# A transformer block with routed experts on one core: reordering the end of the attention stage, and moving the first expert loads into it

## The chip, the cores and the metric

The kernel runs on one core of one Trainium2 chip. The metric is the device time of one execution, in microseconds (us); lower is better. The engines are named as in the profile: PE is the tensor engine (PEld its weight loads), DVE the vector engine, ACT the scalar engine, POOL the GpSimd engine, SP the sync engine, which here only issues DMAs (SPq in the rows).

## The reference

Eight images of 512 tokens, with one class token each (8 x 513 = 4104 rows of 256 numbers), go through one block:

```
h = einsum('bhid,oi,od->bho', x, weighted_sum, weight)        # token embedding
h = concatenate([cls_tok, h], axis=1)
h = h + attention(layernorm(h))          # 16 x 16: each token attends over its own heads
h = h + experts(layernorm(h))

# experts(z): 8 experts, the two best for each row
probs   = softmax(z @ W_router); weights, idx = top_k(probs, 2), normalized
hidden  = silu(z @ W_gate[e] + b_gate[e]) * (z @ W_up[e] + b_up[e])
out     = sum over the row's two experts of weight * (hidden @ W_out[e] + b_out[e])
```

## The kernel before

The program has three stages, each a block of its own in which every engine runs its own list of instructions in the order in which the code writes it, and waits on semaphores. A stage begins when all engines have ended the one before.

**Attention stage** (`attend_stage`). The 33 tiles of tokens (32 of 128 rows, and tile 32, the class tile `CLS`, with 8 rows) go through a software pipeline: iteration `i` runs from -1 to `LAST + 1` = 18, and in one iteration each engine does a different step for different tiles. Up to iteration 16 there are scores, exponents and values to work on beside everything else. Iteration 17 (`LAST`) and iteration 18 are the tail. What they hold:

- Iteration 17: second norm, router matmul (`route`) and top-2 (`route(g)` on DVE) of tiles 26 and 27. With them group 6 (tiles 24 to 27) is complete; a group is four tiles, that is one image, and group 8 is the class tile. Then the last output projections: for tiles 28 to 31 and 32, `transpose_att` on PE into one PSUM bank (`T2_BANK`, bank 6), `copy_attt` on ACT, `project` on PE into `KY_BANK`, `residual` on DVE (it adds the bank to `h`, and takes the statistics), `root2` on POOL (1/sqrt of the variance). The rows that `transpose_att` reads come back from HBM: `store_att(7)`, then `load_rows(7)` on SP's queue.
- The ranking of a group (`ranking` on PE, a product of the 0/1 masks with a triangle of ones; `slots_of` on DVE) gives each routed row its place in `routed`, a buffer in HBM with a region for each expert. `scatter(g)` on POOL then writes the rows there, by 8 indirect DMAs for a group of four tiles and 2 for the class tile.
- Iteration 18: second norm, router and top-2 of tiles 28 to 32, that is groups 7 and 8. The rows to be scattered are made in `zx`, a ring of 8 tiles: `row_high` on ACT, `row_low` on DVE, `row_copy` on ACT. Tile 32 has the place of tile 24 in that ring, so `row_high(32)` waits until group 6 has been scattered. ACT does `row_high` for all five tiles, then `copy_z2t` (what the router matmuls read) for all five.
- POOL calls `root2` for all tiles of iteration 17 before it scatters group 6, and groups 7 and 8 after that:

```
for g in routed_in(LAST) + routed_in(LAST + 1):
    scatter(g)
```

- SP writes rows of padding behind each expert's region once the counts are known (8 DMAs, each after a register load from `pad_at`), and DVE works out `step_tab`: for each of the 40 tiles of 256 routed rows its expert and its place.

**Expert stage** (`expert_stage`). For each tile: load of 256 routed rows (`zg`), transposes on PE, copy on ACT (`zt`), 48 gate/up matmuls, SiLU on ACT, product on DVE, 16 down matmuls, scaling, and an indirect DMA by POOL to `expert_out`. The weights of expert 0 to 7 (`gu` of 1024 KB and `down` of 512 KB each) are loaded by SP behind the row loads of the first 8 tiles; `bd` follows the first pair.

**Combine stage** (`combine_stage`). Reads `expert_out`, adds the two parts to `h`, stores the result.

In the tiles' names of the rows below, buffer numbers are left out: `bank` is any PSUM bank, `z` is z2, `mask`, `rl` and `slot` are as in the code.

Of the kernel before, what the change touches and what calls it, by code (L numbers as in the profile page):

```python
# [17 lines left out]
P = 128  # L18
# [32 lines left out]
VN, RN = 48, 96  # L51
VCOLS = KA * HD + 2 * VN
# [120 lines left out]
def vit_block(nc, x_t, cls, tok_w, tok_ws, w_qkv, b_qkv, w_o, b_o, w_router, w_gu, b_gate, b_up,  # L173
              w_down, b_down, ident, upper, table, steps, out):
    with ExitStack() as ctx:
        ctx.enter_context(nc.allow_low_precision("fp16 halves of fp32 values; masks of zeros and ones"))

        def sb(name, shape, dt=F32):
# [19 lines left out]
            banks=banks,  # L198
        )
        kept["consts"] = ((kept["tab"][:], table), (kept["steps_in"][:], steps), (kept["bu"][:], b_up), (kept["bg"][:], b_gate))  # L200
        attend_stage(nc, banks, kept, x_t, cls, tok_w, tok_ws, w_qkv, b_qkv, w_o, b_o, w_router, w_gu, h, att_dram,
                     vd, gu_split, routed, ident, upper)
# [4 lines left out]
def attend_stage(nc, banks, kept, x_t, cls, tok_w, tok_ws, w_qkv, b_qkv, w_o, b_o, w_router, w_gu, h, att_dram,  # L207
                 vd, gu_split, routed, ident, upper):
# [8 lines left out]
    with ExitStack() as ctx:  # L217
# [6 lines left out]
        xs = sb("xs", [P, XR, XC * P])  # L224
        wtok = sb("wtok", [P, XC, C])
# [23 lines left out]
        qs1 = sb("qs1", [P, P, KB], F16)  # L249
        ks1 = sb("ks1", [P, P, KB], F16)  # L250
        qst = sb("qst", [P, 2, KB, P], F16)
        kst = sb("kst", [P, 2, KB, P], F16)
        nmx = sb("nmx", [P, KA])
        mxs = sb("mxs", [KA, 2, P], F16)
        prob = sb("prob", [P, PR, BLK, P])
# [3 lines left out]
        att = sb("att", [P, 2, KB, TPB, HD])  # L259
        att_c = sb("att_c", [P, HD])  # L260
        rows = sb("rows", [P, 2, TPB, C])
# [28 lines left out]
        gu_in = sb("gu_in", [P, GU])  # L290
        gu16 = sb("gu16", [P, 2, GU], F16)
# [44 lines left out]
        dve_link = sem("dve_link")  # L336

        t2_order = {}
        for i in range(-2, LAST + 2):
            for n in z2_tiles(i):  # L340
# [14 lines left out]
        def _(sp):  # L355
# [89 lines left out]
            for i in range(-2, LAST + 2):  # L445
# [35 lines left out]
            for e in range(E):  # L481
                row = sp.value_load(pad_at[0:1, e:e + 1], min_val=e * REG, max_val=e * REG + NTOK)
                load(routed[bass.ds(row, TR), :].rearrange("(p t) r -> p t r", t=RT), pad_rows[:, :, :], padded)
            sp.wait_ge(padded, 16 * (E + 1))
            sp.wait_ge(gu_stored, 16 * E)

        @block.gpsimd
        def _(pool):
# [65 lines left out]
            for s in range(2):  # L554
                pool.wait_ge(scattered[s], 16 * TOPK * (TPB * (B // 2) + (1 - s)))

        @block.scalar
        def _(act):
            def copy_z2t(n):
# [4 lines left out]
                act.activation(z2t[:, n % 2, :, 0:r], T2_BANK[:, 0:KC * P].rearrange("p (k t) -> p k t", k=KC)[:, :, 0:r], ACT.Copy).then_inc(t2_copied, 1)  # L564

            def copy_attt(n):
# [3 lines left out]
                act.activation(attt[:, n % 2, :, 0:r], T2_BANK[:, 0:KC * P].rearrange("p (k t) -> p k t", k=KC)[:, :, 0:r], ACT.Copy).then_inc(t2_copied, 1)  # L570
# [53 lines left out]
            for i in range(-1, LAST + 2):  # L624
# [11 lines left out]
                for n in z2s:  # L636
                    row_high(n)
                for n in z2s:
                    copy_z2t(n)
                for n in ahead[0:1]:  # L640
                    copy_h(n)
                for g in routed_in(i):
                    router_exp(g)
                if not full:
# [6 lines left out]
                    for n in z2s:  # L651
# [13 lines left out]
        def _(pe):  # L665
            def transpose_z2(n):
                r = rows_in(n)
                pe.wait_ge(z2_done, n + 1)
                wait(pe, t2_copied, t2_order["z2", n])
                for c in range(KC):  # L670
                    last = pe.transpose(T2_BANK[:, c * P:c * P + r], z2[0:r, n % ZR, c * P:(c + 1) * P], id32[0:r, 0:r])
                last.then_inc(t2_done, 1)

            def transpose_att(n):
# [8 lines left out]
                wait(pe, t2_copied, t2_order["att", n])  # L683
                for c in range(KC):
                    last = pe.transpose(T2_BANK[:, c * P:c * P + r], src[:, c * P:(c + 1) * P], id32[0:r, 0:r])
# [144 lines left out]
            for i in range(-1, LAST + 2):  # L830
# [11 lines left out]
                full = len(todo) == NB  # L842
                for m in range(2):
# [46 lines left out]
                for unit in units_of(z2s) if i > LAST else []:  # L890
                    for n in unit:
                        transpose_z2(n)
                    route(unit, y_before, k_now)
# [640 lines left out]
```

## Time and profile before

| | us |
|---|---|
| median of 3 runs | 1075.75 (1074.08 to 1078.0) |
| profiled execution, its time | 1078.84 |
| profiled execution, its span | 1076.6 |
| PE busy | 883.2 (82% of the span) |
| DVE busy | 534.1 (50%) |
| ACT busy | 366.5 (34%) |
| POOL busy | 207.1 (19%) |
| mean granted TensorE clock | 0.906 of full speed |

The time contains the span, which the profiler saw, and a little more around it. Busy shares are means over three stages. In the span's 40 slices of 26.9 us, PE is busy for nine tenths or so in most, but for six, three, one and five tenths in the four slices from 565 us on: there the attention stage ends, and the expert stage begins.

### The profile page before, as it was taken

The page shows a single profiled execution, that of the slowest core. Times are in us where ns is not written, and L with a number is a line of the kernel's source. Part 1 is how long each engine was busy: PE and PEld are TensorE (multiplying, and loading weights), DVE is VectorE, ACT ScalarE, POOL GpSimd, SP SyncE. Part 2 cuts the span into 40 slices and gives each one's busy share as a digit, 9 for nine tenths or more (in the row PEclk, how much of TensorE's full clock was granted, in tenths as well). Part 3 has the DMA queues.
Part 4 walks back from the last instruction along what each step waited for, and adds up shares of the span by engine and source line. Part 5 has one row for each costly group of instructions (what it writes and reads, how often), then busy time and mean ns, then how long its engine had stood idle before and what let it go on. Part 6 is the DMA issues. An engine that isn't in the chain of part 4 may idle for free. (4 is left out here: it accounts for less than half of the span.)

```text
span 1076.6 us, 20838 instructions
## 1 busy us (share of the span) xinstructions
PE 883.2 (82%) x6430; PEld 728.1 (68%) x6431; DVE 534.1 (50%) x1285; ACT 366.5 (34%) x695; POOL 207.1 (19%) x303
## 2 busy tenths in 40 slices
PE   1889899898989989898866315999999999999920
PEld 0667777786777777676755214888888888888810
DVE  5376756767767677676533241233233333332326
ACT  0123334334333343334221112444444444444400
POOL 2010001131413103141031430222222222121210
PEclk9889999999999999999656556999999999999965
DMA  5545463544636345362411137541111111111029
GB/s 168 137 104 173 105 184 86 141 137 115 205 99 205 75 126 172 97 184 49 106 41 49 40 119 302 207 151 59 52 49 59 59 49 51 56 55 59 14 102 367
DMA packets 143542, 123.97 MB, mean 115 GB/s; under 512 B 82968, under 2 KB 118079, under 8 KB 140272
## 3 DMA queue, kind: packets, MB, share of 16 engines
q1 hardware_dynamic: 132256, 101.97, 32.5%
q0 software_dynamic: 6976, 16.89, 4.5%
q10 hardware_dynamic: 4240, 4.20, 1.1%
q8 instruction: 41, 0.67, 0.3%
q14 instruction: 29, 0.24, 0.1%
HBM read 68.72 MB, written 42.58 MB: 103 GB/s over the span
## 5 line engine op out<-in xcount | busy, mean ns | idle before, releaser
L1373 DVE SCALAR_TENSOR_TENSOR hid<-bank,bu,sg 128x256 f32<-128x256 f32 x160 | 77.4, 484 | 217.9 <-ACT sg L1331 216.9
L1395 PE MATMUL bank<-zt,gu 128*128 128x256 f16 x640 | 175.3, 274 | 3.4 <-DMA down<-in_w_down 3.4
L1396 PE MATMUL bank<-zt,gu 128*128 128x256 f16 x640 | 175.3, 274 | 0.0
L1397 PE MATMUL bank<-zt,gu 128*128 128x256 f16 x640 | 175.3, 274 | 0.0
L1406 PE MATMUL bank<-down,hid 128*128 x640 | 159.9, 383 | 0.0
L1331 ACT ACTIVATE sg<-bank,bg,inv_scale 128x256 f32<-128x256 f32 x160 | 90.3, 564 | 178.6 <-PE bank L1397 150.2
L750 PE MATMUL bank<-vb,prob 128*128 128x96 f32 x1026 | 141.7, 291 | 0.5 <-ACT prob L596 0.5
L1310 POOL DMA_INDIRECT expert_out<-yw,zg x80 | 78.8, 985 | 309.8 <-ACT yw L1339 297.6
L750 PEld LDWEIGHTS bank<-vb,prob 128*128 128x128 f32 x1026 | 133.5, 204 | 7.0 <-issue 1.4
L785 PE MATMUL bank<-wtok,xs 128*128 128x256 f32 x512 | 124.1, 383 | 0.0
L1406 PEld LDWEIGHTS bank<-down,hid 128*128 128x128 f32 x640 | 112.2, 190 | 11.3
L785 PEld LDWEIGHTS bank<-wtok,xs 128*128 128x128 f32 x512 | 92.6, 190 | 12.7
L596 ACT ACTIVATE prob<-bank,att_scale 128x512 f32<-128x512 f32 (+1 forms) x129 | 81.4, 682 | 43.0 <-PE bank L706 43.0
L959 DVE TENSOR_REDUCE nmx<-bank 128x4 f32<-128x512 f32 (+1 forms) x129 | 82.7, 682 | 25.6 <-PE bank L706 25.2
L513 POOL DMA_INDIRECT routed<-zx,slot x66 | 66.2, 1003 | 41.8 <-issue 22.9
L1396 PEld LDWEIGHTS bank<-zt,gu 128*128 x640 | 62.9, 98 | 15.2
L1395 PEld LDWEIGHTS bank<-zt,gu 128*128 x640 | 62.9, 98 | 13.8 <-issue 5.1
L1397 PEld LDWEIGHTS bank<-zt,gu 128*128 x640 | 63.0, 98 | 7.5
L1363 DVE SCALAR_TENSOR_TENSOR ye<-bank,inv_scale,bd 128x256 f32<-128x256 f32 x80 | 35.0, 480 | 62.1 <-PE bank L1406 62.1
L1346 ACT ACTIVATE zt<-bank 128x1024 f16<-128x1024 f16 x40 | 41.0, 1024 | 50.2 <-PE bank L1428 50.2
L996 DVE TENSOR_TENSOR h<-bank,h 128x256 f32<-128x256 f32 (+1 forms) x33 | 14.0, 424 | 85.7 <-PE bank L797 85.7
L494 POOL TENSOR_SCALAR rstd<-mv 128x1 f32<-128x1 f32 x33 | 7.4, 225 | 233.1 <-DVE mv L938 226.4
(164 smaller groups left out, 1106.1 us busy)
## 6 DMA issues: line engine op xcount, KB each, us to landing
xs<-in_x_t SPq DMA_DIRECT2D x32, 512.0 KB, 7.6
zg<-routed SPq DMA_DIRECT2D x40, 258.0 KB, 2.7
gu_in<-in_w_gu SPq DMA_DIRECT2D x8, 1024.0 KB, 7.2
gu_halves<-gu SPq DMA_DIRECT2D x8, 1024.0 KB, 5.3
gu<-gu_halves SPq DMA_DIRECT2D x8, 1024.0 KB, 5.3
eo<-expert_out SPq DMA_DIRECT2D x8, 1024.0 KB, 13.8
qs<-hl SPq DMA_DIRECT2D x102, 64.0 KB
ks<-hl SPq DMA_DIRECT2D x102, 64.0 KB
```

Of the source, the lines that this page charges most:

```text
L513: pool.indirect_dma_start(out=routed[:, :], out_offset=bass.IndirectOffsetOnAxis(ap=slot[0:r, g % 2, t, k:k + 1], axis=0), in_=zx[0:r, s0 ...
L596: act.activation(prob[:, x % PR, :, :].rearrange("p j m -> p (j m)")[:, 0:cols], L_BANK[x % 2][:, 0:cols], ACT.Exp, scale=att_scale[:, :]) ...
L750: last = pe.matmul(dst, prob[:, x % PR, j, :], pair, start=True, stop=True)
L785: last = pe.matmul(H_BANK[:, 0:C], xs[:, n % XR, c * P:(c + 1) * P], wtok[:, c, :], start=c == 0, stop=c == XC - 1)
L959: dve.tensor_reduce(nmx[:, at_:at_ + blocks], L_BANK[x % 2][:, 0:blocks * P].rearrange("p (j m) -> p j m", j=blocks), AX.X, ALU.max, negat ...
L1310: pool.indirect_dma_start(out=expert_out[:, :], out_offset=bass.IndirectOffsetOnAxis(ap=zg[:, s, t, ROW - 1:ROW].bitcast(U32), axis=0), in ...
L1331: act.activation(sg[:, c, :], GU_BANK[c][:, 0:TR], ACT.Silu, scale=inv_scale[:, bass.ds(e, 1)], bias=bg[:, bass.ds(e * MC + c, 1)]).then_i ...
L1373: dve.scalar_tensor_tensor(hid[:, s % 2, c, :], GU_BANK[c][:, TR:2 * TR], bu[:, bass.ds(e * MC + c, 1)], sg[:, c, :], ALU.add, ALU.mult).t ...
L1395: pe.matmul(dst, hi, z_hi, start=k == 0, stop=False)
L1396: pe.matmul(dst, hi, z_lo, start=False, stop=False)
L1397: last = pe.matmul(dst, lo, z_hi, start=False, stop=k == KC - 1)
L1406: last = pe.matmul(Y_BANK[t][:, 0:C], hid[:, s % 2, c, t * P:(t + 1) * P], down[:, bass.ds(e * (MC * C) + c * C, C)], start=c == 0, stop=c ...
```

## The change

- PE and DVE, iteration 17: `ranking(6)` and `slots_of(6)` stand ahead of the projections and residuals of tiles 28 to 32, where they stood behind them.
- PE, iterations 17 and 18: transposes go to banks 6 and 2 (`QV_BANK`) in turn, and the transposes of the next tile stand ahead of the projection (or router matmul) of this one.
- ACT, iteration 18: `copy_z2t` of tiles 28 to 32 stands ahead of `row_high(32)`; the row copies of tiles 28 and 29 stand between the `copy_z2t`. DVE: `row_low(32)` stands behind the copies of the router's results, and still ahead of the top-2 of groups 7 and 8.
- The expert stage's buffers `gu`, `down`, `zg` exist from the start, and most large buffers of the attention stage now lie within them (so `xs`, `prob`, `qst` are called `gu` in rows of the changed kernel, `rows` and `att` are called `down`).
- SP: `gu` of experts 0 and 1 is loaded in iteration 16, `down` of both in iteration 17 between `load_rows(7)` and the class rows' load; the first two loads of routed rows stand at the end of the attention stage, and SP, not POOL, waits for the scatters there.
- POOL's own wait for its scatters at the stage's end is gone.

```diff
+        def t2_half(kind, n):
+            k = t2_order[kind, n] - tail
+            return (QV_BANK if k > 0 and k % 2 else T2_BANK)[:, 0:KC * P]
+
+        def t2_free(kind, n):
+
+            k = t2_order[kind, n]
+            return k - 1 if k > tail else k
...
+                if i == LAST - 1:
+                    sp.wait_ge(tok_done, NT - 1)
+                    for e in range(EARLY):
+                        sp.wait_ge(gu_stored, 16 * (e + 1))
+                        sp.dma_start(gu[:, e * 2 * GU:(e + 1) * 2 * GU], gu_split[e]).then_inc(weights_in[e], 16)
                 if i == LAST:
+                    sp.wait_ge(gu_stored, 16 * E)
+                    for e in range(EARLY):
+                        load(down[:, e * 2 * MC * C:(e + 1) * 2 * MC * C].bitcast(F32), w_down[:, e * MC * C:(e + 1) * MC * C], weights_in[e])
                     for s in range(2):
                         sp.wait_ge(att_stored[s], 16 * (B // 2))
...
+            sp.wait_ge(q_ordered, NG)
+            sp.wait_ge(k_ordered, NG)
+            sp.wait_ge(steps_ready, 2)
             sp.wait_ge(padded, 16 * (E + 1))
-            sp.wait_ge(gu_stored, 16 * E)
+            for s in range(2):
+                sp.wait_ge(scattered[s], 16 * TOPK * (TPB * (B // 2) + (1 - s)))
+            for s in range(2):
+                row = sp.value_load(step_tab[0:1, NJ + s:NJ + s + 1], min_val=0, max_val=E * REG)
+                load(zg_tiles[:, s, :, :], routed[bass.ds(row, TR), :].rearrange("(p t) r -> p t r", t=RT), loaded[s])
...
             for g in routed_in(LAST) + routed_in(LAST + 1):
                 scatter(g)
-            for s in range(2):
-                pool.wait_ge(scattered[s], 16 * TOPK * (TPB * (B // 2) + (1 - s)))
...
-                for n in z2s:
+                for n in z2s[0:TPB]:
                     row_high(n)
-                for n in z2s:
+                for n in z2s[0:2]:
                     copy_z2t(n)
+                for n in z2s[2:TPB]:
+                    copy_z2t(n)
+                    row_copy(n - 2)
+                for n in z2s[TPB:]:
+                    copy_z2t(n)
+                    row_high(n)
...
-                    for n in z2s:
+                    for n in z2s[-3:] if i > LAST else z2s:
                         row_copy(n)
...
-                    for n in atts:
+                    for g in routed_in(i):
+                        ranking(g)
+                    for n in atts[0:1]:
                         transpose_att(n)
+                    for k, n in enumerate(atts):
+                        for n_ in atts[k + 1:k + 2]:
+                            transpose_att(n_)
                         project(n, k_now, rl_now)
...
-                    for g in routed_in(i):
-                        ranking(g)
...
-                for n in z2s:
+                for n in z2s[0:TPB]:
                     row_low(n)
                 for unit in units_of(z2s):
                     copy_rl(unit)
+                for n in z2s[TPB:]:
+                    row_low(n)
...
                 if not full:
+                    for g in routed_in(i) if i <= LAST else []:
+                        slots_of(g)
                     for n in atts:
                         residual(n)
```

PE's list in iteration 17, before: L671 are the transposes for the router and L810 the router matmuls of tiles 26 and 27, L685 is `transpose_att`, L795 and L797 are `project`, L819 to L824 the ranking.

```order
L810 MATMUL bank<-wr,z2t 128x128 x4
L685 MATMUL bank<-id,rows 128x128 x2
L795 MATMUL bank<-bo_parts,ones 128x256
L797 MATMUL bank<-wo,attt 128x256 x2
...
L685 MATMUL bank<-id,rows_c 128x8 x2
L795 MATMUL bank<-bo_parts,ones 8x256
L797 MATMUL bank<-wo,attt 8x256 x2
L819 MATMUL bank<-mask,upper 128x128
L821 MATMUL bank<-mask,ones 128x120
```

The same place in the changed kernel (L863 router, L872 to L877 ranking, L738 `transpose_att`, L848 and L850 `project`):

```order
L863 MATMUL bank<-wr,z2t 128x128 x4
L872 MATMUL bank<-mask,upper 128x128
L874 MATMUL bank<-mask,ones 128x120
L874 MATMUL bank<-mask,ones 128x112
L874 MATMUL bank<-mask,ones 128x104
L877 MATMUL bank<-mask,ones 128x96 x4
L738 MATMUL bank<-id,down 128x128 x4
L848 MATMUL bank<-bo_parts,ones 128x256
L850 MATMUL bank<-wo,attt 128x256 x2
L738 MATMUL bank<-id,down 128x128 x2
L848 MATMUL bank<-bo_parts,ones 128x256
```

The ranking moved from behind the last projection to ahead of the first transpose, and two tiles are transposed before the first projection.

ACT's list in iteration 18, before: L604 is `row_high`, L564 `copy_z2t`, L615 the exponent of the router's top values, L609 `row_copy`; the row with 8x256 is tile 32.

```order
L604 ACTIVATE zx<-z 128x256 x4
L604 ACTIVATE zx<-z 8x256
L564 ACTIVATE z2t<-bank 128x256 x4
L564 ACTIVATE z2t<-bank 128x2x8
L615 ACTIVATE ex<-below 128x32
L615 ACTIVATE ex<-below 8x8
L609 ACTIVATE zx<-zx 128x512 x4
L609 ACTIVATE zx<-zx 8x512
```

In the changed kernel (L651 is `row_high`, L611 `copy_z2t`, L662 the exponent, L656 `row_copy`):

```order
L651 ACTIVATE zx<-z 128x256 x4
L611 ACTIVATE z2t<-bank 128x256 x3
L656 ACTIVATE zx<-zx 128x512
L611 ACTIVATE z2t<-bank 128x256
L656 ACTIVATE zx<-zx 128x512
L611 ACTIVATE z2t<-bank 128x2x8
L651 ACTIVATE zx<-z 8x256
L662 ACTIVATE ex<-below 128x32
L662 ACTIVATE ex<-below 8x8
L656 ACTIVATE zx<-zx 128x512 x2
L656 ACTIVATE zx<-zx 8x512
```

`row_high(32)` moved behind the five copies for the router, and two of the four large row copies moved ahead of the exponents.

SP's list around the change of stage, before, from the last write of padding on:

```order
L357 DMA routed<-pad_rows 128x516
L217 UNCONDITIONAL_BRANCH
L1278 UNCONDITIONAL_BRANCH
L1293 TENSOR_LOAD step_tab
L1293 ISA x2
L1295 ISA
L1295 DMA zg<-routed 128x516
L1281 DMA gu<-gu_halves 128x4096
L1282 DMA down<-in_w_down 128x1024
L1284 DMA bd<-in_b_down 128x2048
```

In the changed kernel, where L224 and L1346 are the branches between the stages:

```order
L391 DMA routed<-pad_rows 128x516
L533 TENSOR_LOAD step_tab
L533 ISA x2
L391 ISA
L391 DMA zg<-routed 128x516
L533 TENSOR_LOAD step_tab
L533 ISA x2
L391 ISA
L391 DMA zg<-routed 128x516
L224 UNCONDITIONAL_BRANCH
L1346 UNCONDITIONAL_BRANCH
L1353 DMA bd<-in_b_down 128x2048
```

Two table reads and two row loads moved ahead of the branches; of the first expert's loads only `bd` is left behind them.

## Rows read from the trace of the kernel before

**Rows 1.** Busy by stretch: PE, PEld, DVE, ACT, POOL; PE's clock, DMA share, GB/s
```profile
580.00:600.00 20.00, 14.76 (x43) 8.17 (x43) 6.94 (x28) 2.75 (x7) 3.15 (x8) 0.50 0.10 33
```

**Rows 2.** Timeline of iteration 17: start us, us, engine and line, [idle before <-releaser]
```profile
580.56 0.19 DVE L1041 TENSOR_TENSOR mask<-mask 128x32 bf16<-128x32 f32 x1
...
582.42 0.69 PE L685 MATMUL bank<-id,rows 128*128 128x128 f32 x2 [3.76 <-DMA rows<-att_dram]
583.63 0.37 PE L795 MATMUL bank<-bo_parts,ones 3*128 3x256 bf16 x1 [0.52 <-issue]
...
586.95 0.37 PE L795 MATMUL bank<-bo_parts,ones 3*128 3x256 bf16 x1 [0.52 <-ACT attt L570]
587.24 2.08 PE L797 MATMUL bank<-wo,attt 128*128 128x256 f32 x4
...
589.36 0.42 DVE L996 TENSOR_TENSOR h<-bank,h 128x256 f32<-128x256 f32 x1 [2.22 <-PE bank L797]
...
596.67 0.37 PE L795 MATMUL bank<-bo_parts,ones 3*8 3x256 bf16 x1 [0.41 <-ACT attt L570]
```

**Rows 3.** Timeline of iteration 18, from the last root to the second scatter
```profile
600.33 0.56 POOL L504 TENSOR_TENSOR rstd<-rstd,half 8x1 f32<-8x1 f32 x1
...
601.63 1.24 POOL L513 DMA_INDIRECT routed<-zx,slot  x1 [0.74 <-issue]
...
611.36 0.96 POOL L513 DMA_INDIRECT routed<-zx,slot  x1 [0.30 <-issue]
613.93 0.41 ACT L604 ACTIVATE zx<-z 8x256 f16<-8x256 f32 x1 [11.24 <-DMA routed<-zx,slot]
...
614.38 0.41 DVE L1015 SCALAR_TENSOR_TENSOR zx<-z,zx 8x256 f16<-8x256 f32 x1 [10.49 <-ACT zx L604]
...
623.88 0.35 DVE L1027 MAX8 top<-rl 128x8 f32<-128x8 f32 x4
...
628.26 2.69 ACT L609 ACTIVATE zx<-zx 128x512 f16<-128x512 f16 x5
...
631.23 0.96 POOL L513 DMA_INDIRECT routed<-zx,slot  x1 [18.92 <-ACT zx L609]
```

**Rows 4.** Timeline from the padding to the first expert matmul
```profile
631.80 9.22 SPq L357 DMA_DIRECT2D routed<-pad_rows  x8
...
642.96 0.86 POOL L513 DMA_INDIRECT routed<-zx,slot  x1 [0.30 <-issue]
651.61 0.37 SPq L1295 DMA_DIRECT2D zg<-routed  x1
...
652.97 0.43 SPq L1284 DMA_DIRECT2D bd<-in_b_down  x1
654.16 0.35 SPq L1295 DMA_DIRECT2D zg<-routed  x1
...
654.37 1.03 PE L1428 MATMUL bank<-id,zg 128*128 128x128 f16 x8 [25.02 <-DMA zg<-routed]
...
655.44 1.02 ACT L1346 ACTIVATE zt<-bank 128x1024 f16<-128x1024 f16 x1 [24.49 <-PE bank L1428]
...
658.81 0.39 PE L1395 MATMUL bank<-zt,gu 128*128 128x256 f16 x1 [3.42 <-DMA down<-in_w_down]
```

**Rows 5.** Timelines of POOL and SP at the end of the expert stage
```profile
1031.42 0.98 POOL L1310 DMA_INDIRECT expert_out<-yw,zg  x1 [0.31 <-issue]
...
1040.58 14.66 SPq L1457 DMA_DIRECT2D eo<-expert_out  x8
```

**Rows 6.** The page, costliest groups: line, engine, operation, tiles, count | busy us, mean ns | idle
```profile
L1310 POOL DMA_INDIRECT expert_out<-yw,zg x80 | 78.8, 985 | 309.8 <-ACT yw L1339 297.6
...
L513 POOL DMA_INDIRECT routed<-zx,slot x66 | 66.2, 1003 | 41.8 <-issue 22.9
```

**Rows 7.** Busy time by stretch, as in Rows 1, for two stretches of solid PE work
```profile
555.00:570.00 15.00, 15.00 (x75) 13.35 (x75) 1.03 (x3) 4.00 (x9) 0.79 (x2) 0.50 0.00 0
...
662.00:663.00 1.00, 1.00 (x8) 0.79 (x7) 0.00 (x0) 0.99 (x2) 0.00 (x0) 0.70 1.04 442
```

More of the change, by code:

```diff
@@ L222, in sem, with within @@
             return ctx.enter_context(nc.semaphore(name))
-        xs = sb("xs", [P, XR, XC * P])
-        wtok = sb("wtok", [P, XC, C])
+        place = {}
+        def within(whole, shape, dt=F32):
+            cols = 2 if dt == F32 else 1
+            for size in shape[1:]:
+                cols *= size
+            at_ = place.get(whole.name, 0)
+            place[whole.name] = at_ + cols
+            part = whole[0:shape[0], at_:at_ + cols]
+            part = part.bitcast(F32) if dt == F32 else part
+            names = "abc"[:len(shape) - 1]
+            return part.rearrange(f"p ({' '.join(names)}) -> p {' '.join(names)}", **dict(zip(names, shape[1:])))
+        gu, down, zg = kept["gu"], kept["down"], kept["zg"]
+        xs = within(gu, [P, XR, XC * P])
+        wtok = within(gu, [P, XC, C])
         wqk = sb("wqk", [P, KC, 2, 2, P])
@@ L258, in attend_stage @@
         rc = sb("rc", [P, 2, KB])
-        att = sb("att", [P, 2, KB, TPB, HD])
+        att = within(down, [P, 2 * KB, TPB * HD]).rearrange("p (a b) (c d) -> p a b c d", a=2, c=TPB)
         att_c = sb("att_c", [P, HD])
-        rows = sb("rows", [P, 2, TPB, C])
+        rows = within(down, [P, 2, TPB * C]).rearrange("p a (b c) -> p a b c", b=TPB)
         rows_c = sb("rows_c", [B, C])
@@ L288, in attend_stage @@
         target = sb("target", [P, TPB, TOPK])
-        gu_in = sb("gu_in", [P, GU])
-        gu16 = sb("gu16", [P, 2, GU], F16)
+        gu_in = within(down, [P, 1, GU])[:, 0, :]
+        gu16 = within(gu, [P, 2, GU], F16)
         gmax = sb("gmax", [P, 5])
@@ L889, in _ @@
                     tokens(n, 4, XC)
-                for unit in units_of(z2s) if i > LAST else []:
-                    for n in unit:
+                if i > LAST:
+                    units = units_of(z2s)
+                    for n in units[0]:
                         transpose_z2(n)
-                    route(unit, y_before, k_now)
+                    for k, unit in enumerate(units):
+                        later = units[k + 1] if k + 1 < len(units) else []
+                        for n in later[0:1]:
+                            transpose_z2(n)
+                        route(unit, y_before, k_now)
+                        for n in later[1:2]:
+                            transpose_z2(n)
                 rl_now = max(0, i - 3)
@@ L1204, in _ @@
                         residual(n)
-                for g in routed_in(i) if i <= LAST else []:
-                    slots_of(g)
+                    for g in routed_in(i):
+                        slots_of(g)
                 if todo:
@@ L1262, in expert_stage @@
         yw = sb("yw", [P, 2, RT, C])
[L1263 to L1264 removed]
+        loaded, weights_in = kept["loaded"], kept["weights_in"]
         bd_in = sem("bd_in")
```

65 lines of the change are left out of this document (39 added, 26 removed).

## The prediction, made before the changed kernel had run

> **What bounds the kernel now.** I read the page's slices first, where PE is nearly full all along but in the few behind 565 us. Then busy time by stretch: from 580 to 600 us PE works 14.76 of 20 us at a granted clock of 0.50, which is 1.2 GHz [rows 1]. So this tail is a chain of waits between engines, and the timeline shows which. In iteration 17 the projections follow each other every 3.32 us (bias products at 583.63 and 586.95), starting when the last attention rows have landed from HBM, at 582.42 [rows 2]. In iteration 18 POOL starts to scatter group 6 at 601.63, right behind the class tile's root; ACT's `row_high(32)` waits for the last of those scatters until 613.93, and all of ACT's list stands behind it: the router copies, so PE's router matmuls, so DVE's top-2 of group 7, at 623.88. Only at 631.23 does POOL go on [rows 3]. Then come 10 scatters, the change of stage, the first row load at 651.61, PE's first transposes at 654.37, and the first expert matmul at 658.81, released by weights [rows 4]. From there PE is solid. What is worth counting is thus one number: when that first expert matmul can start. All behind it moves along with it, and up to iteration 16 the engines' lists are unchanged.
>
> **1. Ranking ahead of the projections: 0 us by itself.** The mask is ready at 580.56 + 0.19, the rows at 582.42 [rows 2], so the eight small ranking products fit into PE's wait. But `scatter(6)` still stands behind five `root2` on POOL, of which the last starts at 600.33 [rows 3]. That list is unchanged, and the scatter starts 0.74 us behind that root, as now. The ranking's worth is only what it takes out between the last projection and the roots, which wasn't on that path. If POOL could start at once, there would be 18 us to win; it can't.
>
> **2. Two banks: 1.3 us.** Now a tile costs transpose, copy, projection in series. In the new order the copy is hidden; what remains is the loop through the one projection bank: bias and projection from 586.95 to 587.24 + 2.08 = 589.32, residual 589.36 to 589.78, some 0.1 to wake PE: 2.93 instead of 3.32 [rows 2]. Three full steps save 0.39 each, the last (to 596.67) about 0.15, and the second transpose ahead of the first projection costs under 0.1: 1.3 in sum. From below 0.8, if the third transpose (0.69) ends later than the residual; from above 1.6. The same step has a risk from SP: 1 MB of `down` now stands right behind `load_rows(7)` in the queue. The row load at 651.61 had more than that behind it and still released PE after 2.76 us [rows 4], so I take 0, and 1.2 us of delay as the other end. The class rows, behind that 1 MB, are needed some 10 us later.
>
> **3. Router work ahead of `row_high(32)`: 9.1 us.** PE, ACT and DVE now do the copies and router matmuls of all five tiles while group 6 is being scattered. Even if that takes the 9.95 us from 613.93 to 623.88 [rows 3], it runs from about 600 to 610 and is done before the landing at 612.6. DVE's list, though, has `row_low(32)` ahead of the top-2, and that waits for ACT, which waits for the scatters: the gate stays, only what stands behind it shrinks. From the landing to the top-2 it is now 623.88 - 613.93 = 9.95 us. After, it is `row_high` and `row_low` alone, 614.38 + 0.41 - 613.93 = 0.86 [rows 3]. Saved 9.1. The late one is still the landing, by 1.3 us earlier than 613.93. Then the top-2 starts at about 613.5 instead of 623.88.
>
> **4. Two of four row copies done early: 1.1 us.** Scattering group 7 waits for four copies, each 2.69 / 5 = 0.54, begun at 628.26 behind the class tile's exponent [rows 3]. With two left it starts 1.1 earlier: 11.5 in all, at 619.7, and its last issue ends at 632.3 instead of 642.96 + 0.86 = 643.82 [rows 4].
>
> **5. The change of stage and the early loads: 7.2 us.** From that last issue to the first expert matmul it is now 658.81 - 643.82 = 14.99 us. I take it apart. The landing takes 613.93 - (611.36 + 0.96) = 1.61 [rows 3]. SP's read of the step table takes 654.16 - (652.97 + 0.43) = 0.76. To the row load at 651.61 it is 7.79, so 5.4 remain for closing the stage [rows 4]. At the next change of stage, where no table is read, it is 1040.58 - 1032.40 = 8.18, less a landing 6.6 [rows 5]. The first stage had 66 indirect DMAs, the second 80 [rows 6]: 0.082 us each in both. That looks like work that POOL does for each of its scatters at a stage's end, not like a fixed hand-over. POOL no longer waits for the landing, so I let it start at its last issue: the next stage opens at 632.3 + 5.4 = 637.7. SP meanwhile: scatters landed at 633.9; padding begins about 8 us behind the top-2, at 621.4, takes 9.22 [rows 4] and some 3 to land, 633.6; two table reads and issues of 0.76 + 0.35 end at 636.1. Those are hidden by POOL's 5.4, with 1.6 us to spare; were POOL quick, SP would set the opening at 636.1. The rows, 2.76 after the first issue, are there at 637.5. The weights of experts 0 and 1 are long there, so the first matmul waits only for PE's transposes and ACT's copy: 655.44 + 1.02 - 654.37 = 2.1, and 0.2 of waking. In sum 5.4 + 2.3 = 7.7 to 7.8 against 14.99. If closing begins only at the landing, 1.6 less is won; if SP sets it, 1.6 more. The 2 MB of `gu` in iteration 16 go at about 551 us, when SP has nothing queued behind and the DMA share is 0.00 from 555 on [rows 7]; its cover gone, it would delay the attention rows by some 5 us.
>
> **Sum:** 1.3 + 9.1 + 1.1 + 7.2 = 18.7 us. The profiled execution took 1078.84 with a span of 1076.6, so it would be 1060.1 with a span of 1057.9. The median of the runs shown is 3.1 below that execution: 1057.
>
> **Rivals.**
>
> - *A second wait at the opening* (chance 0.10): the stage closes later than POOL's 5.4, because closing begins at the landing and something else, such as the 1 MB `bd` load that DVE needs, comes late. For it: two closings are all that I have. Price up to 4 us: 1061.
> - *PE's clock comes back in the projections* (0.08): PE's gaps there shrink from 5.2 of 20 us to under 1. At 2.4 GHz a projection's 2.08 would be about half, so four steps win 1 us each: 1053. Against it: PE was solid from 555 to 570 us, with the clock at 0.50 throughout [rows 7].
> - *The clock comes back later in the expert stage* (0.08). Now PE starts there at 658.81, and the clock is between its two levels at 662 to 663 [rows 7], some 4 us later; at 555 to 570 it took over 15. Twelve more microseconds at 1.2 GHz do six microseconds' work: 1063.
> - *Slower than before* (0.03): the same mechanism, longer. Each us at 1.2 GHz loses half a us, so it decides from 37 us on that nothing is won, and at some 50 us the time is 1080. No stretch of this trace comes near that with PE full. The Trainium skill (TensorE: Matmul & The Clock Gate, on the caveats of the HAM trace) says that the gate has been seen stuck at a reduced rate for more than 50 us; by that sentence this rival would come true if it fell on the expert stage's start, and the trace here shows about 16 us at most with PE full.
> - *The early loads and the new layout don't do what they say* (0.05): only steps 2 to 4 hold and the opening keeps its 14.99: 11.5 won, 1064. Shared storage could also lengthen iterations 0 to 16, by 1.3 us each before all is lost; the lists and shapes are the same, so I give that little (within the 0.03 above).
>
> One more rule was weighed for step 4. The first scatter of group 6 took 1.24, a later one 0.96 [rows 3]. The Trainium skill (DMA: Bandwidth & Descriptors, SWDGE vs HWDGE vs iDMA) has POOL write its descriptors to SBUF, where DVE can lock it out. By it the second batch would lose at most some 0.5 us beside DVE's step-table work, which also stands beside it now.
>
> **How the numbers follow.** The forecast holds with 0.66. Its own spread is 1.2 late rows, plus or minus 1.6 for closing, 0.5 for the bank loop, up to 1.7 for where the clock turns, and 2 for the runs themselves (1074.08 to 1078.0): 1053 to 1062. The two rivals above 1062 hold 0.13, the clock rival below reaches 1053 and less. I let the range go from 1052 to 1064. Within 0.3% (3.2 us), about what a measurement of this kernel can tell from no change, would need 15 us of 18.7 to vanish: 0.02. Slower 0.03, faster 0.95.
>
> **What the changed profile would show.** Step 1: ranking rows on PE between the router matmuls and 582, and still the first group-6 scatter right behind the class tile's root, at about 600.3. Step 2: bias products every 2.9 us. Step 3: router matmuls done before the landing, and DVE's first MAX8 of iteration 18 under 1 us behind `row_high(32)`, at about 613.5. Step 4: the second scatter batch from about 619.7. Step 5: transposes by about 638, the first L1465 matmul about 640.2, 7.8 us behind POOL's last issue. The prediction is wrong if the transposes wait for `zg`, if the opening stays 7 us or more behind the landing, or if the clock stays at 0.50 long after 644.

## The result, and the profile after

| | before | changed |
|---|---|---|
| median of 4 runs each, us | 1076.88 (1074.08 to 1078.33) | 1061.75 (1059.3 to 1062.26) |
| profiled execution, its time | 1078.84 | 1061.33 |
| profiled execution, its span | 1076.6 | 1059.3 |
| start of the first expert matmul | 658.81 | 641.52 |
| from there to the span's end | 417.8 | 417.8 |

The ratio is 0.9858, with a 95% interval of 0.9831 to 0.9885: 15.1 us faster, between 12 and 18. Two later sets of the same pair gave 0.9832 (0.9758 to 0.9906) and 0.9847 (0.98 to 0.9895), that is 18.1 and 16.5 us. The forecast was 18.7 less, with a range of 1052 to 1064. The ratios, and the medians of all tables, are of fast runs: one run of the kernel before in the last set, 1093.08 us, was slow and is left out.

The spans differ by 17.3, and so do the starts of the first expert matmul. One number carried the change, as the prediction had it. The page's slices (tenths of busy time), before and changed, show that the hole became shorter:

```profile
PE   1889899898989989898866315999999999999920
```

```profile
PE   0888999898998989989668708999999999999910
```

To compare the ends of two executions one needs a common start, since what comes before varies. I take the last attention normalization (the last RECIPROCAL on DVE), and call "the tail" what lies between its start and the first expert matmul. In the kernel before the tail began here (timeline: start us, us, engine and line), so it is 658.81 - 573.79 = 85.0 us, by [rows 4]:

```profile
573.79 0.25 DVE L982 RECIPROCAL rc<-bank 128x16 f32<-128x16 f32 x1
```

The changed kernel's timeline of iteration 17, which answers to [rows 2]:

```profile
576.04 0.25 DVE L1047 RECIPROCAL rc<-bank 128x16 f32<-128x16 f32 x1
...
581.75 0.23 PE L872 MATMUL bank<-mask,upper 128*128 128x128 bf16 x1 [2.15 <-DVE mask L1106]
...
584.02 1.12 PE L738 MATMUL bank<-id,down 128*128 128x128 f32 x4 [1.73 <-DMA down<-att_dram]
...
585.24 0.36 PE L848 MATMUL bank<-bo_parts,ones 3*128 3x256 bf16 x1
...
587.64 0.42 DVE L1061 TENSOR_TENSOR h<-bank,h 128x256 f32<-128x256 f32 x1 [3.79 <-PE bank L850]
...
588.32 0.37 PE L848 MATMUL bank<-bo_parts,ones 3*128 3x256 bf16 x1 [0.29 <-DVE h L1061]
...
597.58 0.37 PE L848 MATMUL bank<-bo_parts,ones 3*8 3x256 bf16 x1 [0.71 <-DVE h L1061]
```

The ranking fits into PE's wait for the rows, behind the mask. The projections' releaser changed from ACT's copy to DVE's residual, which is the loop through the one bank; it takes 3.08 us, not 2.93. Iteration 18, answering to [rows 3]:

```profile
601.39 0.63 POOL L553 TENSOR_TENSOR rstd<-rstd,half 8x1 f32<-8x1 f32 x1
...
602.21 1.09 POOL L562 DMA_INDIRECT routed<-zx,slot  x1 [0.19 <-issue]
...
610.29 0.15 DVE L1085 COPY rl<-bank 8x8 f32<-8x8 f32 x1 [1.19 <-PE bank L863]
...
611.38 0.96 POOL L562 DMA_INDIRECT routed<-zx,slot  x1 [0.30 <-issue]
613.90 0.41 ACT L651 ACTIVATE zx<-z 8x256 f16<-8x256 f32 x1 [4.73 <-DMA routed<-zx,slot]
...
614.69 0.35 DVE L1092 MAX8 top<-rl 128x8 f32<-128x8 f32 x4
...
619.07 1.65 ACT L656 ACTIVATE zx<-zx 128x512 f16<-128x512 f16 x3
...
621.00 0.96 POOL L562 DMA_INDIRECT routed<-zx,slot  x1 [8.66 <-ACT zx L656]
```

The router's last result is there at 610.29, and everything waits for the landing at 613.90: that gate stayed, and the top-2 stands 0.79 us behind it. The end of the stage, answering to [rows 4]:

```profile
622.68 9.22 SPq L391 DMA_DIRECT2D routed<-pad_rows  x8
...
632.59 0.86 POOL L562 DMA_INDIRECT routed<-zx,slot  x1 [0.31 <-issue]
635.80 1.49 SPq L391 DMA_DIRECT2D zg<-routed  x2
639.16 0.34 SPq L1353 DMA_DIRECT2D bd<-in_b_down  x1
639.21 1.01 PE L1498 MATMUL bank<-id,zg 128*128 128x128 f16 x8 [19.06 <-PEq L224]
...
641.52 0.39 PE L1465 MATMUL bank<-zt,gu 128*128 128x256 f16 x1 [1.31 <-ACT zt L1416]
```

PE's transposes are released by the stage's opening (L224), no longer by rows or weights.

Step by step through both tails, as differences of starts in the two profiles:

| from, to | before | changed | won | forecast |
|---|---|---|---|---|
| last normalization, first `transpose_att` | 8.63 | 7.98 | 0.65 | 0 |
| there, to the last bias product | 14.25 | 13.56 | 0.7 | 1.3 |
| there, to the first group-6 scatter | 4.96 | 4.63 | 0.3 | 0 |
| there, to `row_high(32)` (the landing) | 12.30 | 11.69 | 0.6 | 0 |
| there, to the top-2 of group 7 | 9.95 | 0.79 | 9.2 | 9.1 |
| there, to the first group-7 scatter | 7.35 | 6.31 | 1.0 | 1.1 |
| there, to the end of the last issue | 12.59 | 12.45 | 0.1 | 0 |
| there, to the first expert matmul | 14.99 | 8.07 | 6.9 | 7.2 |
| sum | 85.0 | 65.5 | 19.5 | 18.7 |

The tail is 19.5 us shorter, and the spans only 17.3, because it began 2.25 us later, at 576.04 instead of 573.79. Whether that belongs to the change had to be tested.

Two parts of the table were not forecast by size. The class tile's root and group 6's slots end together in the kernel before: the root at 600.33 + 0.56 = 600.89 [rows 3], the slots at 600.84, by this row of DVE:

```profile
600.67 0.17 DVE L1071 CAST slot<-slot_f 128x8 uint32<-128x8 f32 x1
```

So the scatter, which reads the slots, waited for both. And the engine that closes the stage can be seen: POOL's list for a stage ends with a DRAIN instruction. These are its rows in the kernel before, for the attention stage and the expert stage (count; least, median and most ns; start in us):

```profile
L217 POOLq DRAIN  x1: 5461/5461/5461, 645.2 to 645.2; - x1
...
L1247 POOLq DRAIN  x1: 6588/6588/6588, 1033.8 to 1033.8; - x1
```

### The profile page after: what moved, and what is told of

Same layout as the page of the kernel before. It is cut to its first block and busy times, and to the rows that moved or that the text cites. A ratio compares the mean times of both kernels' runs of the same rounds, so it can differ in the third digit from the quotient of the medians.

```text
span 1059.3 us, 20837 instructions
## 1 busy us (share of the span) xinstructions
PE 879.5 (83%) x6430; PEld 724.6 (68%) x6431; DVE 534.8 (50%) x1285; ACT 366.1 (35%) x695; POOL 206.9 (20%) x303
## 5 line engine op out<-in xcount | busy, mean ns | idle before, releaser
L803 PE MATMUL bank<-vb,gu 128*128 128x96 f32 x1026 | 138.1, 286 | 0.5 <-ACT gu L643 0.5
L803 PEld LDWEIGHTS bank<-vb,gu 128*128 128x128 f32 x1026 | 130.1, 200 | 7.0 <-issue 1.4
L838 PE MATMUL bank<-gu 128*128 128x256 f32 x512 | 124.9, 385 | 0.0
L838 PEld LDWEIGHTS bank<-gu 128*128 128x128 f32 x512 | 93.2, 191 | 12.8
L643 ACT ACTIVATE gu<-bank,att_scale 128x512 f32<-128x512 f32 (+1 forms) x129 | 81.4, 682 | 40.5 <-PE bank L759 40.5
L759 PE MATMUL bank<-gu 56*128 56x128 f16 (+1 forms) x1026 | 53.8, 227 | 44.1 <-DVE nmx L1024 23.8
L759 PEld LDWEIGHTS bank<-gu 56*128 56x128 f16 (+1 forms) x1026 | 30.5, 97 | 80.8 <-DVE nmx L1024 29.8
L1143 DVE COPY gu<-zg 128x2048 f16<-128x2048 f16 x34 | 67.1, 2016 | 0.0
```

The costliest lines, as they stand in the source:

```text
L643: act.activation(prob[:, x % PR, :, :].rearrange("p j m -> p (j m)")[:, 0:cols], L_BANK[x % 2][:, 0:cols], ACT.Exp, scale=att_scale[:, :]) ...
L759: last[tau] = pe.matmul(L_BANK[(x + tau) % 2][:, j * P:(j + 1) * P], left[r, s, k, :], right[r, s, k, :], start=True, stop=True)
L803: last = pe.matmul(dst, prob[:, x % PR, j, :], pair, start=True, stop=True)
L838: last = pe.matmul(H_BANK[:, 0:C], xs[:, n % XR, c * P:(c + 1) * P], wtok[:, c, :], start=c == 0, stop=c == XC - 1)
```

## The experiments

The table has all twelve runs: nine variants, the changed kernel twice more, and the kernel before once more. "Tail" is from each one's profile. In three profiles of the changed kernel it was 65.48, 65.46 and 65.53, and in two of the kernel before 85.0 and 84.8, so some tenths of a microsecond can be read there, where the times of one kernel on one chip lie 3 to 15 us apart. The ratios are not quotients of the medians beside them, and differ from those by up to 0.2%. The runs from `d_loads_back` to `g_scatter_early` were on another chip, without the changed kernel beside them.

| kernel | median, us | kernel before beside it | ratio (95%) | tail | tail against changed |
|---|---|---|---|---|---|
| after_again | 1059.49 | 1079.37 | 0.9832 (0.9758 to 0.9906) | 65.5 | 0 |
| after_third | 1060.92 | 1077.78 | 0.9847 (0.98 to 0.9895) | 65.5 | 0 |
| a_rank_back | 1065.44 | 1079.37 | 0.9885 (0.9817 to 0.9953) | 66.5 | +1.0 |
| b_one_bank | 1061.76 | 1079.37 | 0.985 (0.9784 to 0.9916) | 66.2 | +0.8 |
| c_high_first | 1066.76 | 1079.37 | 0.9891 (0.9824 to 0.9958) | 73.8 | +8.3 |
| d_loads_back | 1064.28 | 1078.29 | 0.9861 (0.9818 to 0.9904) | 71.9 | +6.4 |
| e_pool_waits | 1059.44 | 1078.29 | 0.981 (0.9763 to 0.9858) | 67.3 | +1.8 |
| f_twice | 1062.93 | 1078.29 | 0.9878 (0.9806 to 0.9949) | 68.1 | +2.6 |
| g_scatter_early | 1058.03 | 1078.29 | 0.9804 (0.976 to 0.9847) | 61.75 | -3.7 |
| g2_group7_first | 1050.6 | 1077.78 | 0.9766 (0.9719 to 0.9812) | 59.3 | -6.2 |
| h_only_router_order | 1063.51 | 1077.78 | 0.986 (0.9805 to 0.9915) | 74.3 | +8.8 |
| before_again | 1071.85, one run | 1077.78 | none | 84.8 | +19.3 |

### The same kernels again: is the late start the new layout?

> The changed kernel as it is, beside the others on the same chip. Both theories: 1061.8 us, within 2 us. It gives a second profile of attention iterations up to 16, whose end (store of the last attention rows) came 2.3 us later than before in the first profile. If that lateness is the new layout of the buffers, it is there again, by 2 us or more; if it is where the granted clock happened to be low, it moves by 1 us or more either way.

> The changed kernel a third time, for more rounds. If my reading of the first profiles holds (the tail, from the last attention normalization to the first expert matmul, is 19.5 us shorter, and what lies before it scatters by some us from one execution to the next, 572 to 579 us in eight profiles of this layout), the median of differences is 16 to 20 us, and the tail in its profile is 65.5 us within 0.2. If the new layout makes the iterations longer, the medians stay at 15 us or less.

> The kernel before, for a second profile of its iterations. The tail, from the last attention normalization to the first expert matmul, should be 85.0 us again within 0.3. What lies before it ended at 573.8 us in the first profile: if it moves by 1 us or more here, the difference of 2.3 us to the changed kernel's first profile says nothing on the layout.

The second profile of the kernel before has its last normalization, and its first expert matmul, 8 us sooner than the first:

```profile
565.79 0.25 DVE L982 RECIPROCAL rc<-bank 128x16 f32<-128x16 f32 x1
...
650.58 0.39 PE L1395 MATMUL bank<-zt,gu 128*128 128x256 f16 x1 [3.23 <-DMA down<-in_w_down]
```

The changed kernel's three stand at 576.04, 575.51 and 569.60; all eleven profiles of the new layout lie between 568.6 and 578.8, with a mean of 574.0. The three of the old layout are 573.8, 565.8 and 568.2 (`h`), a mean of 569.3. One kernel's profiles differ by 6 to 8 us there, so the 2.25 us of the first pair tell nothing by themselves. The means differ by 4.7; with three profiles on one side and a scatter of 3 to 4 us that is at the edge of chance.

The timed runs point the same way. Take from each kernel's mean time the tail of its own profile; what is left is longer with the new layout in all four sets of runs: by 4.2 us in the first pair, by 1.9 in the set with `after_again`, `a`, `b` and `c`, by 1.1 in that with `d` to `g`, and by 2.0 in the last (where `h` counts as old layout), each with a standard error of 1 to 2 us. So a cost of the new layout of some 1 to 4 us ahead of the tail is likely. It isn't shown: no run changed the layout alone, and kernels of one layout differ by as much (`a` has 4.4 us more outside its tail than `after_again`, and `h` 4.5 less than the kernel before beside it). The early loads don't seem to be its cause, as `d_loads_back`, without them, begins its tail at 574.65.

The granted clock from 0 to 565 us is 0.94 or 0.95 in early and in late profiles. From 100 to 200 us it is 0.90 in `g_scatter_early`, the latest of all, and 0.93 in `d_loads_back`, but 0.98 in the first profile of the kernel before and 1.00 in the eleven others; the ninth of the 33 normalizations starts at 190.0 us in `g_scatter_early` and at 179.2 to 185.5 in the others. So part of the variation goes along with the clock, and the rest wasn't explained.

### Undoing one part each

**a_rank_back**: ranking and slots of group 6 back behind the projections.

```diff
-                    for g in routed_in(i):
-                        ranking(g)
                     for n in atts[0:1]:
                         transpose_att(n)
...
                         values(i, b, x)
+                    for g in routed_in(i):
+                        ranking(g)
```

> The changed kernel with ranking(6) and slots_of(6) back behind the last projections and residuals. My theory, that POOL's scatter of group 6 is held by the last root and not by the ranking: the first scatter comes 0.3 to 1 us later, and the time goes up by 0.3 to 1 us. Rival, that the ranking's early place is what let the tail start sooner: 5 us or more.

Timeline of `a_rank_back`: the last root, and the first scatter.

```profile
603.74 0.56 POOL L553 TENSOR_TENSOR rstd<-rstd,half 8x1 f32<-8x1 f32 x1
605.03 1.24 POOL L562 DMA_INDIRECT routed<-zx,slot  x1 [0.74 <-issue]
```

The gap behind the root is 0.74 as in the kernel before, against 0.19 with the ranking early; the two first scatters take 1.24 and 1.55, against 1.09 and 1.14. The tail is 1.0 us longer. The rival's 5 us aren't in it: the root holds the scatter. The median is 3.7 to 6 above the changed kernel's, more than I expected. The profiled execution's tail began at 578.55, the second latest of all, but the three others are as long and have no profile. Only the 1.0 is shown to be the edit's; what made the rest stays open.

**b_one_bank**: `T2_BANK` alone, each transpose right ahead of its projection, and each pair of router transposes ahead of its `route`.

```diff
-            return (QV_BANK if k > 0 and k % 2 else T2_BANK)[:, 0:KC * P]
+            return T2_BANK[:, 0:KC * P]
...
-            return k - 1 if k > tail else k
+            return k
```

> The changed kernel with one bank for the transposes, each transpose right ahead of its projection as before. My theory: the bias products are 3.32 us apart again instead of 3.08, and the time goes up by 0.7 us (at most 1.3), since the router work of iteration 18 is hidden behind the scatters either way. Rival, that the second bank also carries iteration 18: 3 us or more, with the router's last result behind the landing of the scatters.

Timeline of `b_one_bank`, two of the five bias products:

```profile
585.36 0.37 PE L848 MATMUL bank<-bo_parts,ones 3*128 3x256 bf16 x1 [0.52 <-ACT attt L617]
588.67 0.37 PE L848 MATMUL bank<-bo_parts,ones 3*128 3x256 bf16 x1 [0.52 <-ACT attt L617]
```

3.32 us apart again, with ACT's copy as the releaser; 0.8 us in the tail, as expected. Iteration 18 stays hidden with one bank.

**c_high_first**: ACT's and DVE's order of iteration 18 as before.

```diff
-                for n in z2s[0:TPB]:
+                for n in z2s:
                     row_high(n)
...
-                for n in z2s[TPB:]:
-                    row_low(n)
```

> The changed kernel with ACT's and DVE's order of iteration 18 as before: row_high(32) ahead of the router copies, all row copies at the end. My theory: all router work stands behind the landing again, 9.2 us, and the four row copies behind the exponent cost 1.1 us more: 10.3 us slower, about 1072. Rival, that the early loads and two banks gave most of the gain: 5 us or less.

Timeline of `c_high_first` from the landing on:

```profile
610.09 0.41 ACT L651 ACTIVATE zx<-z 8x256 f16<-8x256 f32 x1 [11.42 <-DMA routed<-zx,slot]
...
617.75 0.35 DVE L1086 MAX8 top<-rl 128x8 f32<-128x8 f32 x4
...
625.10 0.96 POOL L562 DMA_INDIRECT routed<-zx,slot  x1 [16.80 <-ACT zx L656]
```

The top-2 is 7.66 us behind the landing, not 9.95. Where the router work is exposed, the second bank and the transposes' new order, which this kernel keeps, shorten it by 2.3 us; so undoing this part costs 6.9 + 1.0, and 8.3 in the tail, instead of my 10.3. The parts don't simply add up: the second bank is worth 0.8 with this step made, and, by an estimate from this stretch, about 3 without it.

**h_only_router_order**: the reverse, the kernel before with only this order changed.

> The kernel before with nothing but the new order of iteration 18 on ACT and DVE (row_high(32) and row_low(32) behind the router copies, two row copies early). My theory: the landing stays where it is, the top-2 follows it by 0.8 us instead of 9.95, the copies save 1.1: 10.2 us less than before, in the tail and in the time. Rival, that with one bank the router's chain of iteration 18 ends behind the landing: 7 us or less.

Its timeline, from the landing on:

```profile
608.18 0.41 ACT L604 ACTIVATE zx<-z 8x256 f16<-8x256 f32 x1 [2.84 <-DMA routed<-zx,slot]
...
608.97 0.35 DVE L1033 MAX8 top<-rl 128x8 f32<-128x8 f32 x4
...
615.28 0.95 POOL L513 DMA_INDIRECT routed<-zx,slot  x1 [8.66 <-ACT zx L609]
```

0.79 and 6.31, as in the changed kernel: 10.5 to 10.7 us in the tail from some lines moved. ACT still waits 2.84 us for the scatters, so with one bank, too, the router's copies are done before the landing.

**d_loads_back**: `gu`, `down` and the two row loads back in the expert stage.

```diff
-EARLY = 2
+EARLY = 0
...
-            for s in range(2):
-                row = sp.value_load(step_tab[0:1, NJ + s:NJ + s + 1], min_val=0, max_val=E * REG)
-                load(zg_tiles[:, s, :, :], routed[bass.ds(row, TR), :].rearrange("(p t) r -> p t r", t=RT), loaded[s])
```

> The changed kernel with all early loads back in the expert stage (rows of tiles 0 and 1, gu and down of experts 0 and 1); SP still waits for the scatters at the stage's end, POOL doesn't. My theory: the stage opens 5.7 us behind POOL's last issue as in the changed kernel, and from the opening to the first expert matmul it takes 8.0 us as before instead of 2.4: 5.6 us slower, 1067.4. Rival, that the loads are hidden behind the opening and only POOL's missing wait gained: 1 us or less.

Its timeline, from POOL's last issue on:

```profile
631.69 0.86 POOL L552 DMA_INDIRECT routed<-zx,slot  x1 [0.30 <-issue]
...
641.56 1.03 PE L1488 MATMUL bank<-id,zg 128*128 128x128 f16 x8 [22.21 <-DMA zg<-routed]
...
646.52 0.39 PE L1455 MATMUL bank<-zt,gu 128*128 128x256 f16 x1 [3.92 <-DMA down<-in_w_down]
```

From the last issue to the first matmul it is 13.97 us instead of 8.07, 5.9 more (forecast 5.6), with the old releasers back. The median, 1064.28, is 3 us below the 1067.4 expected, within the scatter of the times. The other 0.5 is at the tail's start: see the last section.

### What closes the stage

**e_pool_waits** puts POOL's wait back:

```diff
             for g in routed_in(LAST) + routed_in(LAST + 1):
                 scatter(g)
+            for s in range(2):
+                pool.wait_ge(scattered[s], 16 * TOPK * (TPB * (B // 2) + (1 - s)))
```

> The changed kernel with POOL's wait for its scatters put back at the end of its list, everything else as changed. My theory, that closing the stage is POOL's own work of 5.5 us and starts when POOL's list ends: the opening moves by the landing, 1.5 us, so 1.5 us slower. Rival, that closing starts with the landing whatever POOL's list says: 0 us.

Its timeline, POOL's last issue and PE's first transposes:

```profile
629.41 0.86 POOL L562 DMA_INDIRECT routed<-zx,slot  x1 [0.30 <-issue]
...
637.81 1.01 PE L1500 MATMUL bank<-id,zg 128*128 128x128 f16 x8 [20.75 <-PEq L224]
```

And its DRAIN, which starts when the last scatter has landed:

```profile
L224 POOLq DRAIN  x1: 5461/5461/5461, 632.1 to 632.1; - x1
```

In the changed kernel POOL's DRAIN starts at 625.6, while scatters are still being issued, and ends at 638.92, 5.47 us behind the end of the last issue.

**f_twice** does the scatters of groups 0 to 3 twice, in iterations in which POOL is idle (98 indirect DMAs instead of 66):

```diff
+                for g in routed_in(i - 1):
+                    if g < 4:
+                        scatter(g, again=True)
```

> The changed kernel with the scatters of groups 0 to 3 done twice (the same rows to the same places, the second time in the same iteration behind the roots, when POOL has time): 98 indirect DMAs in the stage instead of 66. Theory one, closing costs POOL 0.082 us for each indirect DMA of the stage: the stage opens 8.3 us behind the last issue instead of 5.7, 2.6 us slower. Theory two, closing is a fixed cost: 5.7 us again, no difference. The iterations themselves should not change by more than 1 us.

The same two rows of its timeline:

```profile
630.99 0.86 POOL L564 DMA_INDIRECT routed<-zx,slot  x1 [0.30 <-issue]
...
640.22 1.01 PE L1503 MATMUL bank<-id,zg 128*128 128x128 f16 x8 [21.56 <-PEq L224]
```

From the end of the last issue to PE's start it is 5.76 us in the changed kernel, 7.54 with POOL's wait (1.8 more), and 8.37 in `f_twice`: 2.61 more for 32 indirect DMAs that had landed in earlier iterations, 0.082 each. A fixed cost would have given 5.76. Theory one holds, in its size too. All but two of these DMAs write 128 rows each, so a cost for each DMA and a cost for each of its rows aren't told apart.

### One and two steps further

**g_scatter_early**: group 6 is scattered ahead of the last five roots, and its last two row copies come ahead of the attention copies.

```diff
+                if i == LAST:
+                    for g in routed_in(LAST):
+                        scatter(g)
                 for n in att_tiles(i):
                     root2(n)
```

> The changed kernel with one step more: the row copies of tiles 26 and 27 ahead of the attention copies on ACT, and the scatter of group 6 ahead of the last five roots on POOL. My theory: the scatter starts at about 584.5 and has landed by 596, so row_high(32) waits for nothing; DVE's top-2 then follows the router's last result (610.3) instead of the landing (613.9), 4.2 us sooner: 1057.6. Rival, that the roots, now behind the scatters, come late and hold the second norm: no gain or slower by up to 2 us.

Its timeline, where POOL begins group 6, and where DVE comes to group 7:

```profile
587.43 1.09 POOL L562 DMA_INDIRECT routed<-zx,slot  x1 [8.15 <-DVE slot L1141]
588.83 0.96 POOL L562 DMA_INDIRECT routed<-zx,slot  x1 [0.30 <-issue]
...
613.20 0.15 DVE L1090 COPY rl<-bank 8x8 f32<-8x8 f32 x1 [1.19 <-PE bank L868]
613.28 0.40 DVE L1085 SCALAR_TENSOR_TENSOR zx<-z,zx 8x256 f16<-8x256 f32 x1
613.61 0.35 DVE L1097 MAX8 top<-rl 128x8 f32<-128x8 f32 x4
```

Now the ranking's early place pays: the scatter follows the slots, and the gate is the router's last result. 3.7 us off the tail, 4.2 expected (`row_low(32)` stands between the result and the top-2). The roots hold nothing.

**g2_group7_first** adds group 7's top-2 ahead of the class tile's result, and the row copies ahead of `copy_z2t(32)`.

```diff
+                for n in z2s[2:TPB]:
+                    row_copy(n)
                 for n in z2s[TPB:]:
                     copy_z2t(n)
                     row_high(n)
```

> The kernel with the early scatter of group 6, and in iteration 18 all four large row copies ahead of the class tile's router copy on ACT, and group 7's top-2 and slots ahead of the class tile's results on DVE. My theory: the top-2 follows the router's second result instead of the third, 1.7 us sooner, and the scatter of group 7 waits for the slots, 4.8 us behind the top-2 instead of 6.3, so 3.2 us less than with the early scatter alone, a tail of 58.5 us, and a time of 7 us below the changed kernel's. Rival: SP's writes of padding, which still follow group 8's count, now end last and set the opening: half of that, a tail of 60 us or more.

Its timeline, from the router's second result to PE's transposes:

```profile
601.67 0.17 DVE L1092 COPY rl<-bank 128x16 f32<-128x16 f32 x1 [3.23 <-PE bank L870]
601.88 0.37 DVE L1099 MAX8 top<-rl 128x8 f32<-128x8 f32 x4
...
606.66 1.09 POOL L562 DMA_INDIRECT routed<-zx,slot  x1 [11.89 <-DVE slot L1143]
...
622.89 1.49 SPq L391 DMA_DIRECT2D zg<-routed  x2
...
625.54 1.03 PE L1508 MATMUL bank<-id,zg 128*128 128x128 f16 x8 [17.77 <-DMA zg<-routed]
```

The top-2 follows the second result, and the scatter the slots, 4.78 us behind: 3.1 us sooner, as expected. But PE's transposes now wait for rows, since the padding ends last and the row loads stand behind it; 0.8 is given back, and the tail is 59.3 instead of 58.5. The median is 1050.6, 27 us below the kernel before (25 by the ratio) and 10 below the changed kernel on the same chip, of which the tail explains 6.2. This kernel beats both.

## Why the prediction was right, and where it wasn't

The time, 1061.75, lies in the range, and the gain's cause is the one forecast: the first expert matmul comes sooner, and nothing behind it changes. That the tail's sum came so near, 19.5 for 18.7, is partly luck: 1.7 us were won in steps priced at nothing, and 0.9 lost in steps 2, 4 and 5. By the prediction's own steps:

- **Step 1, the ranking, 0 us:** this step missed. `scatter(6)` did stay behind the last root, as said, but the ranking is worth 1.0 us. The prediction put it off the path, yet the slots came as late as the root (600.84 and 600.89). The gap behind the root, 0.74 in a row with "issue", looked like a fixed cost of POOL's, and is 0.19 when the slots have long been there; and the first two scatters became shorter by 0.5.
- **Step 2, two banks:** the mechanism held, the size was too large, 0.7 instead of 1.3. The term that failed is the wake of PE behind the residual: 588.06 to 588.32 is 0.26 instead of my 0.1, so the loop takes 3.08, and the last step, to the class tile, wins nothing. The risk of late rows had the wrong sign: they came 0.65 sooner.
- **Step 3, 9.1 us:** 9.16 measured; `c` and `h` show it undone and alone.
- **Step 4, 1.1 us:** 1.04.
- **Step 5, 7.2 us:** 6.9. The reading of the 5.4 us as POOL's work for each of its indirect DMAs, from two changes of stage alone, is what `f_twice` confirmed, and `e_pool_waits` that it starts with the end of POOL's list; POOL's DRAIN is the instruction that takes it. From the last issue to PE's start it took 5.76 and from there 2.31, 8.07 against my 7.7 to 7.8.
- **The lists up to iteration 16 are unchanged, so all else moves along:** this is the weak term. The forecast of the tail was 0.8 too small, and that of the time 3.6 too large. The three pairs gave 15.1, 18.1 and 16.5 us by their ratios, all below the tail's 19.5. The prediction put the new layout at nothing in its sum; a cost of 1 to 4 us there is likely, but not separated from the scatter of single executions, whose tails begin up to 10 us apart over all profiles of the new layout. The range had put only 2 us of such scatter in.
- **Rivals:** PE's clock did not come back in the projections, which kept their 2.08 us. Its condition wasn't met either: PE's gaps did not shrink to under 1 us, as from 584.02 to 600 us it is busy 13.94 of 15.98 us at 0.50. No second wait came at the opening: PE's transposes follow it at once, and `bd`, issued at 639.16, held nothing in the 417.8 us behind. The early loads did what they say (`d_loads_back`). The expert stage's clock rose at its start as before. In the changed profile (windows of busy time, the granted clock third from the end) the first 2.7 us of expert matmuls run at 0.50 (1.2 GHz), and the next 0.8 us hold the change to the upper level:

```profile
641.50:644.20 2.70, 2.68 (x13) 1.94 (x14) 0.00 (x0) 0.00 (x0) 0.00 (x0) 0.50 0.91 317
644.20:645.00 0.80, 0.80 (x8) 0.63 (x7) 0.00 (x0) 0.61 (x1) 0.00 (x0) 0.81 1.00 397
```

## What to carry to other kernels

Where engines run fixed lists, look for the one instruction that waits for something far away (here a buffer's place in a ring) and ask what stands behind it and doesn't need it; moving it was worth half of this change, with a few lines. Price a moved part by what still gates its consumer: the early ranking was worth 1 us as long as POOL did five roots first, and it opened 3.7 us more once POOL's list was reordered as well. When an edit moves less than executions scatter, compare a stretch between two events in the trace instead of totals.

## What the runs showed of the hardware that I had not expected

- **Ending a stage costs POOL 0.082 us for each indirect DMA it issued in it**, also for those long landed. The prediction had guessed it; the runs bear it out. POOL's DRAIN takes 5.46 us behind 66 of them, 6.59 behind the expert stage's 80, and 98 take 2.61 us more than 66. It starts when POOL's list ends, and overlaps the last landing if POOL doesn't wait for it.
- **An indirect scatter's issue is longer beside DVE work**: 1.24 and 1.55 us in `a_rank_back`, where DVE works on full tiles, and 1.22 for one of group 7 in the changed kernel, beside DVE's work on `step_tab`; 1.09 and then 0.96 in `g_scatter_early`, where DVE is idle behind the slots. The Trainium skill (DMA: Bandwidth & Descriptors, SWDGE vs HWDGE vs iDMA) says that POOL writes its descriptors to SBUF, where DVE locks it out while it works in its 2-port mode. These numbers agree with a lock of that kind, though no run here shows DVE's mode or separates this from other causes.
- **The last attention rows landed 0.6 us sooner with 1 MB of weight loads behind them** than with the write of padding behind them: 584.02 - 580.51 = 3.5 us after SP's issue, where it was 4.15. In `d_loads_back`, where the padding is next again, the tail's first step is 8.52 instead of 7.98. Whether it is the kind of transfer or its place was not tested.
